# Moving the transposed-shift copy to ACT and the sequence gate into layer 1's bodies

### Which function is being tuned?

```python
h = _layernorm(x, axis=-1) * (1 + ca) + sa
x = x + ga * _L0_attn_ref(h, ...)                 # outer attention, 16 heads of 8, no mask
h = _layernorm(x, axis=-1) * (1 + cb) + sb
x = x + gb * _L0_ffn_ref(h, ...)

def _L0_ffn_ref(x, ...):                          # L = 2 layers, E = 8 experts, K = 2 chosen
    for l in range(L):
        x = x + _attn(_ln(x, ln1_w[l], ln1_b[l]), ...)          # causal
        h = _ln(x, ln2_w[l], ln2_b[l])
        moe = _token_moe if l % 2 == 0 else _seq_moe
        x = x + moe(h, gate_w[l], gate_b[l], e_w1[l], e_b1[l], e_w2[l], e_b2[l])
    return x

def _seq_moe(h, gw, gb, w1, b1, w2, b2):
    cw = _combine_weights(h.mean(axis=1) @ gw + gb)             # softmax over the best 2 of 8
    for e in range(E):
        out = out + _ffn(h, w1[e], b1[e], w2[e], b2[e]) * cw[:, e, None, None]
```

### Which lines change?

It has four parts. (1) ACT in place of DVE copies the transposed shift rows out of PSUM, in all three attentions (96 copies). (2) In layer 1 each batch from the first is normalised, transposed and scaled for its sequence experts inside the body two later, as layer 0 does for its tokens; the hidden inputs of six batches are spilled to DRAM and loaded back once the stacks that they overlay are free. The gate is computed for seven batches in the last body, and for the eighth between the first four experts; the experts' weights for the later turns wait for both. (3) Pool fetches one batch, prepares layer 1's first batch, and fetches the rest between and behind its pieces; the finishing of fetched tokens moves five steps later in layer 1's first body. (4) In layer 0's last body Pool scatters the whole of batch 6, and the first line of the split of the maxima becomes a scalar_tensor_tensor.

```diff
 # SyncE
+            def spill_hidden(b):
+                sp.wait_ge(tok["hT_ready"], Q0 + b + 1)
+                sp.dma_start(hT_dram[b], yT[:, :]).then_inc(seq["hT_spilled"], 16)
+            def load_hidden(batches_):
+                sp.wait_ge(layer[1].s["scores_k"], (2 * NB - 1) * UNITS)
+                for b in range(*batches_):
+                    sp.wait_ge(seq["hT_spilled"], (NB - 2) * 16)
+                    sp.dma_start(hT_all[:, b * S:(b + 1) * S], hT_dram[b]).then_inc(seq["hT_loaded"], 16)
...
+                        if ph is layer[1] and NB + 2 <= i < 2 * NB:
+                            spill_hidden(i - NB - 2)
...
+                        if ph is layer[1] and i >= 2 * NB - 1:
+                            load_hidden((0, 2) if i < 2 * NB else (2, NB - 2))
...
-            sp.wait_ge(seq["picked"], 1)
+            sp.wait_ge(tok["finished"], NB)
+            sp.wait_ge(layer[1].s["av_done"], (2 * NB - 1) * STEPS)
             def fill_slots(j):
+                sp.wait_ge(seq["picked"], 2 if isinstance(j, int) and j else 1)
                 for slot in range(NSLOT):
...
                     wait(sp, seq["accumulated"], n - NSLOT + 1)
-                    sp.wait_ge(seq["picked"], 1)
...
             fill_slots(0)
-            with sp.Fori(1, NB // 2) as j:
+            with sp.Fori(1, NB // 2 - 1) as j:
                 fill_slots(j)
+            fill_slots(NB // 2 - 1)
 # Pool
+                                    if i == NB:
+                                        route_scatter(i - 2, SCATTER_STEPS.index(k) + 4)
...
+                            if ph is layer[1] and i >= NB + 2 and k < 2:
+                                route_normalise(i - 2, k)
+                            if ph is layer[1] and i == 2 * NB and k == 9:
+                                sequence_gap(0)
-                            if routed_at(ph, i, 1) and k == 15:
+                            if ph is not outer and i >= ph.first_batch + 1 and k == 15:
                                 route_rstd(i - 1)
...
-            for b in range(3):
-                for m in range(2 * TC):
-                    fetch(b, b % 2, m)
-            for piece in READY:
+            for m in range(2 * TC):
+                fetch(0, 0, m)
+            for piece in READY[0:3]:
                 ready1(piece, NB, 0)
+            for m in range(3):
+                fetch(1, 1, m)
+            for piece in READY[3:9]:
+                ready1(piece, NB, 0)
+            for m in range(3, 2 * TC):
+                fetch(1, 1, m)
             for piece in READY[0:3]:
                 ready1(piece, NB + 1, 1)
+            for m in range(2 * TC):
+                fetch(2, 0, m)
             run1()
-            wait(pool, layer[1].s["residual_done"], 2 * NB)
... (the add and pow over all 32 chunks removed)
+            route_normalise(2 * NB - 1, 0)
+            route_normalise(2 * NB - 1, 1)
+            sequence_gap(1)
 # ACT
+            def sequence_affine(b):
+                act.wait_ge(tok["xT_ready"], Q0 + b + 1)
+                if b >= NB - 2:
+                    act.wait_ge(layer[1].s["scores_k"], (2 * NB - 1) * UNITS)
+                dst = yT[:, :] if b < NB - 2 else hT_all[:, b * S:(b + 1) * S]
+                act.activation(dst, MA[:, :], ACT.Identity, bias=cols[:, LN2B + 1:LN2B + 2],
+                               scale=cols[:, LN2W + 1:LN2W + 2], accum_out=hsum[:, b:b + 1]).then_inc(tok["hT_ready"], 1)
...
+                def copy_shift(b, g):
+                    act.wait_ge(s["max_T"], b * G + g + 1)
+                    wait(act, rows_shifted(ph, g), (b * (G // 2) + g // 2) * (16 * SHIFT_DMAS))
+                    act.activation(shift[g % 2][:, :], MA[:, :].bitcast(BF16)[0:2 * HG, 0:S], ACT.Copy)\
+                        .then_inc(s["shift_copied"], 1)
...
+                                if n == 2 and k == 0 and prev:
+                                    copy_shift(i - 1, G - 1)
+                                elif n == 2 and k and k % TC == 0 and cur:
+                                    copy_shift(i, k // TC - 1)
...
+                                if n == 1 and k == 6 and ph is layer[1] and i >= NB + 2:
+                                    sequence_affine(i - NB - 2)
... (in seq_experts)
+                    if isinstance(j, int) and n == 1:
+                        sequence_affine(NB - 1)
 # DVE
-                    dve.tensor_scalar(t[:, :, 0, :], rm, -1.0, None, ALU.mult).then_inc(s["shift_half"], 1)
+                    zero = mask_q[:, 0:TC * HG].rearrange("p (c h) -> p c h", h=HG)
+                    dve.scalar_tensor_tensor(t[:, :, 0, :], rm, -1.0, zero, ALU.mult, ALU.add).then_inc(s["shift_half"], 1)
...
-                def copy_shift(b, g):
-                    dve.wait_ge(s["max_T"], b * G + g + 1)
-                    wait(dve, rows_shifted(ph, g), (b * (G // 2) + g // 2) * (16 * SHIFT_DMAS))
-                    dve.tensor_copy(shift[g % 2][:, :], MA[:, :].bitcast(BF16)[0:2 * HG, 0:S]).then_inc(s["shift_copied"], 1)
...
-                            if k == LAG + sel + 3 and routed_at(ph, i, 1):
+                            if k == LAG + sel + 3 and prev and ph is not outer:
                                 route_stats(i - 1)
-                            if k == LAG + sel + 3 and prev and ph is layer[1]:
-                                sequence_stats(i - 1)
+                            if ph is layer[1] and i == 2 * NB and k in SEQ_GATE:      # (8, 12, 15)
+                                sequence_gate(0, SEQ_GATE.index(k))
... (after run1: bn_aggr, normalisation and gate of all 8 batches removed; in seq_apply:)
+                    if isinstance(j, int) and slot < 3:
+                        sequence_gate(1, slot)
 # TensorE
+                            if ph is layer[1] and i >= NB + 2 and k == 5:
+                                take("A")
+                                route_T(i - 2)
+                                freed["A"] = (tok["hT_ready"], R0 + i - 1)
+                            if ph is layer[1] and i == 2 * NB and k == 7:
+                                take("A")
+                                sequence_logits(0)
+                                freed["A"] = (seq["gate_chain"], 1)
+                            if ph is layer[1] and i == 2 * NB and k == 14:
+                                take("B")
+                                sequence_spread(0)
+                                freed["B"] = (seq["gate_chain"], 8)
...
                     expert_up(seq, n + NBLK, w1_slot[slot], hT_all[:, bass.ds((j * 2 + slot // 2) * S, S)])
+                    if isinstance(j, int) and n == 1:
+                        take("A")
+                        route_T(2 * NB - 1)
+                        freed["A"] = (tok["hT_ready"], Q0 + NB)
+                    if isinstance(j, int) and n == 2:
+                        take("A")
+                        sequence_logits(1)
+                    if isinstance(j, int) and n == 3:
+                        take("B")
+                        sequence_spread(1)
                     if slot or not isinstance(j, int):
                         expert_down(seq, n + (NBLK - 1), (slot - 1) % 2, w2_slot[(slot - 1) % NSLOT])
```

More of the change, by code:

```diff
@@ L228, in adaln_block @@
         blk_row = sb("blk_row", [1, NTAB], I32)
[L229 to L233, removed]
         hsum = sb("hsum", [P, NB])
@@ L252, in adaln_block @@
         k_dram = nc.dram_tensor("k_parts_dram", [2, NPROD, P // 2, S], BF16, kind="Internal").ap()
+        hT_dram = nc.dram_tensor("seq_hidden_input_dram", [NB - 2, P, S], F32, kind="Internal").ap()
         routed = nc.dram_tensor("routed_rows_dram", [ROWS, P], F32, kind="Internal").ap()
@@ L329, in adaln_block @@
         seq = {n: sem(f"s_{n}") for n in (
-            "mv_chain", "aggregated", "rstd_chain", "rstd_ready", "gate_chain",
+            "gate_chain", "hT_spilled", "hT_loaded",
             "both_ready", "both_B", "picked",
@@ L341, in adaln_block @@
         SLOT_DMAS = 4
+        HEAD = NB - 1
         def rows_shifted(ph, g):
@@ L702, in route_normalise @@
                 if piece == 0:
-                    wait(pool, x_rows_out[b % 2], b // 2 * (16 * 2 * TC) + (0 if b % 2 else FILLED) if b > 1 else 0)
+                    if b < NB:
+                        wait(pool, x_rows_out[b % 2], b // 2 * (16 * 2 * TC) + (0 if b % 2 else FILLED) if b > 1 else 0)
                     wait(pool, tok["xT_ready"], R0 + b - 1 if b > 1 else 0)
-                    pool.tensor_tensor(t, tokens(yr, b), mean_var2[:, :, 0:1].to_broadcast([P, TC, P]), ALU.subtract)\
+                    pool.tensor_tensor(t, tokens(yr, b % NB), mean_var2[:, :, 0:1].to_broadcast([P, TC, P]), ALU.subtract)\
                         .then_inc(tok["rstd_chain"], 1)
@@ L737, in route_scatter, with sequence_gap @@
                     .then_inc(x_rows_out[b % 2], 16)
+            def sequence_gap(m):
+                r = slice(0, (HEAD, 1)[m])
+                wait(pool, seq["gap_ready"], NB + 1 + m)
```

(105 more changed lines are left out.)

7 lines of the change are left out of this document (removed).

### Where does the old version spend its time?

The page is one execution under the profiler, slowest core; times in us unless marked ns, Lnnn a source line. Parts: engine busy times, 40 slices in busy tenths (PEclk is TensorE's granted clock), DMA queues, the critical chain, the costliest instruction groups (busy, mean ns, idle before and its releaser), DMA issues.

```text
span 1757.7 us, 34731 instructions
## 1 busy us (share of the span) xinstructions
PE 1448.2 (82%) x9799; PEld 733.8 (42%) x9799; DVE 1152.5 (66%) x3992; ACT 948.7 (54%) x2082; POOL 732.6 (42%) x880
## 2 busy tenths in 40 slices
PE   5688888888886998988985699715898999994996
PEld 2123333233222444444443688701344444442675
DVE  4688888989807889888873011115888988863343
ACT  1177667777743656665662455402566666662432
POOL 5313213232404557776656211173666655421122
PEclk9999999999957999999996899956999999995998
DMA  3634433334402332333301344323333333300431
GB/s 80 173 105 103 122 73 85 103 103 121 97 25 67 76 72 46 74 72 82 85 13 35 115 136 136 97 50 84 77 70 83 86 81 74 74 2 13 105 103 45
DMA packets 92496, 142.52 MB, mean 81 GB/s; under 512 B 15351, under 2 KB 79054, under 8 KB 87438
## 3 DMA queue, kind: packets, MB, share of 16 engines
q1 hardware_dynamic: 84046, 102.04, 25.4%
q0 software_dynamic: 8272, 38.42, 6.8%
HBM read 90.44 MB, written 66.85 MB: 89 GB/s over the span
## 4 chain that ended last, share of the span: by engine, by line
PE 61%; DVE 11%; issue 11%; ACT 6%; POOL 5%; DMA 4%; SPq 2%; DVEq 0%; ACTq 0%; POOLq 0%
PE bank L1756 14%; PE bank L1741 12%; PE bank L1726 7%; PE bank L1689 5%; PE bank L1878 4%; ACT work L1008 4%; PE bank L1848 3%; PE bank L1855 3%; PE bank L1893 3%; DVE bank L1353 3%; DVE row_max L1356 2%; PE bank L1614 1%; DMA stacks<-shift 1%; DVE row_max L1353 1%; PE bank L1667 1%
## 5 line engine op out<-in xcount | busy, mean ns | idle before, releaser
L1008 ACT ACTIVATE work<-bank 128x512 f32<-128x512 f32 (+3 forms) x1536 | 677.4, 492 | 431.5 <-PE bank L1741 419.9
L1353 DVE CUSTOM_DVE_ANT_0 bank<-bank,mask_q 128x512 f32<-128x512 f32 (+3 forms) x1024 | 479.3, 508 | 121.1 <-PE bank L1726 75.1
L1726 PE MATMUL bank<-stacks 48*128 48x512 bf16 (+4 forms) x1536 | 478.3, 344 | 78.1 <-DVE row_max L1353 30.3
L1741 PE MATMUL bank<-stacks 50*128 50x512 bf16 (+4 forms) x1536 | 471.6, 341 | 67.5 <-ACT work L1008 50.3
L1356 DVE TENSOR_REDUCE row_max<-bank 128x1 f32<-128x512 f32 x512 | 323.7, 680 | 62.9 <-PE bank L1726 61.6
L1756 PE MATMUL bank<-work,Vt 128*32 128x512 f32 (+3 forms) x3072 | 344.8, 522 | 11.3 <-ACT av_sb L1014 7.3
L1741 PEld LDWEIGHTS bank<-stacks 128*128 128x128 bf16 (+1 forms) x1536 | 140.4, 100 | 431.2 <-ACT work L1008 320.0
L801 POOL TENSOR_SCALAR_AFFINE_SELECT work<-work 128x512 f32<-128x512 f32 x256 | 163.4, 638 | 306.9 <-ACT work L1008 305.9
L1726 PEld LDWEIGHTS bank<-stacks 112*128 112x128 bf16 (+1 forms) x1536 | 139.4, 98 | 174.7 <-DVE row_max L1353 76.3
L1353 DVE DVE_READ_ACCUMULATOR2_ANT row_max<- 128x1 f32 x1024 | 140.2, 137 | 0.1
L1501 DVE TENSOR_TENSOR work<-bank,qk_f 128x256 f32<-128x256 f32 x39 | 16.6, 425 | 151.5 <-PE bank L1878 151.5
(11 more groups left out here) (228 smaller groups left out, 1782.2 us busy)
## 6 DMA issues: line engine op xcount, KB each, us to landing
stacks<-q_parts_dram SPq DMA_DIRECT2D x48, 384.0 KB, 5.9
stacks<-k_parts_dram SPq DMA_DIRECT2D x48, 384.0 KB, 5.4
work<-in_L_ffn_e_w_dram POOLq DMA_DIRECT2D x39, 256.0 KB, 2.9
q_parts_dram<-q_parts SPq DMA_DIRECT2D x48, 192.0 KB, 2.7
w_sb<-in_L_ffn_e_w_dram SPq DMA_DIRECT2D x32, 256.0 KB, 3.0
q_parts_dram<-q_parts SPq DMA_DIRECT2D x48, 128.0 KB, 2.7
stacks<-shift SPq DMA_DIRECT2D x384, 2.0 KB
k_parts_dram<-k_parts SPq DMA_DIRECT2D x32, 192.0 KB
```

Source lines behind the costliest of these rows:

```text
L1008: act.activation(probs(ph, step)[:, second_head(ph, n), :], bank_k(ph, u)[:, 0:w], ACT.Exp, scale=SCALE).then_inc(s["exp_done"], 1)
L1353: dve.tensor_tensor_reduce(bank_q(ph, v)[:, 0:w], bank_q(ph, v)[:, 0:w], mask_q[:, S - w:S], 1.0, NEG, ALU.add, ALU.max, row_max[:, at:at ...
L1726: pe.matmul(bank_q(ph, v)[:, 0:w], queries[rows_, h // 2, c * P:(c + 1) * P], Ks[q][rows_, h // 2, 0:w], start=True, stop=True).then_inc(s ...
L1741: pe.matmul(bank_k(ph, u)[:, 0:S - lo], Ks[q][rows_, h // 2, c * P:(c + 1) * P], queries[rows_, h // 2, lo:S], start=True, stop=True).then ...
```

### What were the times without the change?

| | |
|---|---|
| time, median of 3 runs | 1745.22 us (1741.92 to 1747.16) |
| the profiled execution | 1759.2 us, its span 1757.7 us |
| busy: PE, DVE, ACT, POOL | 1448.2 (82%), 1152.5 (66%), 948.7 (54%), 732.6 us (42%) |
| outer attention | about 40 to 461 us of the span |
| layer 0's attention | about 500 to 965 us |
| token experts | about 973 to 1134 us |
| hand-over to layer 1 | about 1134 to 1201 us |
| layer 1's attention | about 1201 to 1598 us |
| gate of the sequences, then their experts | 1598 to 1628, then to 1757.7 us |
| one ACT pass of exp (line 1008), mean | 492 ns |

### What was predicted before the run?

In the bodies TensorE was taken as nearest to full, its second matmuls waiting 84.8 us for ACT's exps. Terms -22 + 10 - 14 - 5 + 6 = -25 us took 1745 to 1720 us, range 1700 to 1740.

### Did it help?

The edit cost 2.8% of the run time.

The kernel after takes 1790.68 us (median of 4 runs, 1784.08 to 1799.49) against 1743.57 us for the kernel before in the same comparison: a ratio of 1.0284, 95% interval 1.0250 to 1.0317. It is slower by 47 to 50 us, where 1720 us had been forecast.

A forecast was written before the change was run, and what follows sets the result against it.

The forecast's parts named there:

- The hand-over after layer 1: From layer 1's last residual to the first expert matmul: gating seven batches inside the bodies takes away about 22 us.
- The 8 us: Second turn's expert weight loads wait for the eighth batch's gate, behind the third expert's DVE work: about 8 us back.
- the 2 us for the gate work among the experts: After layer 1, gate work for the eighth batch inserted among the experts: 2 us added.
- The hand-over to layer 1: At layer 1's start 8 fetches instead of 24 precede Pool's normalising, which begins near 1152, about 14 us earlier.
- The copy: In the bodies DVE loses 96 copies, 39 us, and ACT gains them; 5 us of it reach the end.
- the way to end slower: ACT's extra work holds the two second-pass banks; 47 us of copies plus 6 outweigh 26: about 1772 us; slower 0.07.
- The bodies of layer 1: Normalising, transposing, scaling and spilling inside six bodies of layer 1 costs about 1 us each, 6 us in all.

### Why was the prediction wrong?

The main cause of the measured outcome: moving the shift copy to ACT costs 43 to 49 us by itself. The kernel before with that move alone took 1789.6 us against 1740.3 (ratio 1.0277), and the changed kernel with the copy back on DVE took 1748.0 in place of 1790.7. The forecast's sum had nothing for it. A second cost of about 23 us is one wait that the change adds: ACT waits for a store to DRAM to release a tile that it wants again. With both taken out the kernel took 1724.6 us, 1.4% under before.

Step by step:

- **The hand-over after layer 1: right in kind, one term too many.** The forecast took 22 us off for gating seven batches early, and put 8 us back for weight loads that would wait for the eighth batch's gate. The stretch from the last residual to the first expert matmul fell from 30.9 to 9.7 us, 21.2 us. The 8 us did not come: a plain misreading of the code. Inside the hardware loop the turn is no Python integer, so the loads there wait for the first gate only; the second is awaited ahead of the last turn alone (not of all later turns, as the section on the change has it). The trace has the slot's reload at 1666.88 us, directly after the first expert's DVE work (1665.57, 1.13 us long). The whole tail shrank by 20.3 us, where 12 were forecast; so of the 2 us for the gate work among the experts at most 0.9 came.
- **The hand-over to layer 1: right.** Fourteen microseconds were forecast for fetching one batch in place of three before the first normalisation. Pool begins 3.9 us after the first batch's rows begin to be finished, where it was 18.4. From the first block's load to the first residual of layer 1, which holds more than this, it is 298.9 us, where it was 313.3; the five traces with this part of the change are 10.7 to 16.8 us shorter there.
- **The copy: the step that failed.** The forecast saw DVE lose 39 us of work in 96 copies, gave 5 of them to the end, and put the 96 passes that ACT gains at nothing in its sum. Measured is 43 to 49 us the other way. Busy shares hid it: ACT is busy 54% and DVE 66% of the span, and the copy looked like work moved from the fuller to the emptier engine. But ACT stands in a ring with TensorE. The second pass has two banks, and every exp gives one back; the exps of the first chunk of a group mostly take 0.57 to 0.60 us each, as long as the copy, which was put into the step with four of them, between the third and the fourth. It delays the fourth exp and those behind it, so the matmuls that want their banks, and with them, as TensorE works in the order of its program, the first-pass matmuls that stand behind. DVE, with three banks, gained nothing that reached the end: with the copy alone moved, the first-pass weight loads' waits for DVE fell from 76.3 to 54.1 us over the span, while those of the second pass for ACT rose from 320.0 to 358.1. That ACT's time alone does it was shown with an added pass of 0.612 us in the kernel before, for which nothing waits: 1791.8 us against 1747.3, ratio 1.0257. The out-projection, which also waits for the copy, is not the cause: one step later, and so clear of it, the changed kernel took 1800.6 us. That it is the number of banks is read from the program and the waits; no run gave the second pass a third one. The forecast had named this as the way to end slower, with 1772 us, and gave it 0.07; its 47 us for the copies (0.49 us each, where the trace has 0.57) is near what they cost, and what it lacked is the wait below. The other new instruction in these bodies, the changed form of the split, costs nothing that shows: with the copy back on DVE, the outer attention's first to seventh residual takes 324.1 us, where it was 323.9.
- **How 96 x 0.57 us become 43 to 49.** It is near their sum, 55 us, though ACT idled for 46% of the span before; but it is made up of two things. With the copy alone moved TensorE's idle time over the span (span less the matmuls' busy time) grew from 309.5 to 338.7 us, 29 us; in layer 0 that was all of the 9.5 us. A lower clock goes with the rest: the mean granted clock of the timed runs is 0.914, where it is 0.922 for the kernel before. In one body of layer 0 of the changed kernel the matmuls took 45.2 us in place of 43.8 with the mean granted clock at 0.97 in place of 1.00, and TensorE's idle time grew from 4.6 to 6.0 us, half and half. With the added pass the clock of that body was 0.91 and it took 54.5 us.
- **Where the copy's cost lies.** With the copy alone moved 17.8 us are in the outer attention up to its seventh residual (with 41 us at 1.2 GHz there against 10), 5.0 from its last residual to layer 0's first, 9.5 in layer 0 and 4.2 in layer 1: 36 of the 49 us. The seventh residual of the outer attention starts at 467.2 to 469.9 us in the three traces without a pass on ACT and at 478.7 to 488.6 in the five with one. The trace of the kernel before hides this at the end of the outer attention, where one body took 58.2 us in place of 45.0, mostly at 1.2 GHz.
- **The bodies of layer 1: the size was off by one wait.** The forecast had 6 us for normalising, transposing, scaling and spilling. Layer 1 grew by 39.5 us between its first and last residual (310.4 to 349.9). The copy back on DVE takes 15.9 of them off. The hidden input in a tile of its own takes 18.7 more (334.0 to 315.3), and 4.9 are left, where the forecast had 6 for the work itself; that they agree so well is partly luck, as this trace has 16 us at 1.2 GHz there and the one of before has 25. The spill was priced as work of a DMA queue, and the question that was not asked is who needs the tile next. The values were there by 1379.7 us in one body; SyncE issues the spill at 1393.94, behind the spill of the key parts and others. ACT got to write the tile at 1398.89, having stood for 3.15 us with its exps behind. ACT's waits of 14.6 us in five bodies, and TensorE's out-projection behind them, became 23 us in the kernel's time; the clock fell as well (45 us of layer 1 at 1.2 GHz, 23 without the wait).
- **Not forecast: 4 us lost after layer 0.** From its last residual to the first block's load it is 31.2 or 31.3 us in the five traces that scatter batch 6 whole in the last body, and 27.3 us in the three that leave its second half for later. Pool's four more scatters, about 1.26 us apart, stand ahead of the last batch's normalisation, and TensorE's wait for that grew from 6.0 to 10.3 us. That part was not run alone.

The Trainium skill, page "VectorE: DVE Perf Modes", in the table of its section on the TRN2 errata, gives ScalarE 172 cycles and one more for each element from PSUM to SBUF at 1.2 GHz: by that, an estimate, 570 ns for 512 elements whatever the number of partitions; the trace has 570 ns for the copy of 8 partitions. The Trainium skill's page "DMA: Bandwidth & Descriptors", section "Anatomy of one DMA — SWDGE (gpsimd) path", puts about 2 us of fixed time on a DMA that GpSimd issues and lays most of it on the receipt of the write; the six spills here, which SyncE issues, took 2.1 to 5.0 us from issue to landing, so they neither bear the figure out nor speak against it.

What stays open: whether the spill issued earlier in SyncE's program would do as well as a tile of its own; what the whole scatter of batch 6 costs alone; and how much of each cost is the clock, as the time at 1.2 GHz differs from trace to trace. Next to the sequence work the pass costs 11 to 16 us in layer 1 (326.6 against 315.3, 349.9 against 334.0), and alone 7.6 us of TensorE's time, which a better clock hid down to 4.2 (314.6 against 310.4).

### What carries over to other kernels?

Before moving work to the engine with the lower busy share, look at who waits for whom: work put ahead of instructions that give banks back to TensorE can cost most of its length though the engine is idle for half of the time (here 43 to 49 us for 55 us of passes), and an idle pass at that place prices it without the move. For a store that a change adds, ask when the next writer wants the stored tile, and where the store stands in its queue; a tile of its own was worth as much as all the early gating. In loops built by a hardware loop, check for each wait whether the turn is a number or a register there.

### What was not expected of the hardware?

More time at 1.2 GHz went with small delays of TensorE, though not evenly. The stretch of layer 0 that takes 334 us had 32 to 36 us at 1.2 GHz in the three traces with no pass on ACT, 44 to 55 in the three of the changed kernel with the copy on ACT, and 68 with the idle pass added to the kernel before. With the copy alone moved it had 36 us, and the stretch took 343.6 us. Which comes first, the delay or the clock, no run shows.

Single executions carry long stretches at 1.2 GHz that others lack. In three of the eight traces one of 51 to 58 us stands at the end of the outer attention; in the other five it is 20 to 24 us. Windows of the kernel before and of the changed one with the copy back on DVE: 14 us from outer's seventh residual on, then from that residual to the last:

```profile
469.48:483.58 14.10, 10.66 (x78) 3.06 (x76) 12.86 (x33) 9.06 (x17) 6.85 (x8) 1.00 0.93 223
469.48:527.70 58.22, 47.66 (x220) 15.29 (x218) 14.93 (x41) 28.48 (x53) 10.36 (x9) 0.62 0.27 73
```

```profile
469.89:484.00 14.11, 10.92 (x82) 3.23 (x84) 12.87 (x33) 9.14 (x18) 6.83 (x8) 1.00 0.93 222
469.89:514.84 44.95, 33.89 (x220) 12.27 (x218) 14.93 (x40) 28.45 (x53) 10.34 (x9) 0.96 0.35 94
```

TensorE had done nearly the same up to the point where the first one's clock fell. The same 220 matmuls then took 58.2 us in the one and 45.0 in the other, so 13 us of a single trace can be the clock's alone.
